# Work split over positions in quarters instead of halves around a 256-step recurrence

### What does this kernel compute?

```python
x = x + attention(layernorm(x), ctx, ctx)                      # 32 heads, 64 context rows
g = silu(layernorm(x) @ Wg.T) * (layernorm(x) @ Wu.T)           # int4 weights with scales, 512 -> 1792
x = x + g @ Wd.T
# recurrence over the 256 positions, 4 batches in parallel, state of 64 per batch
def step(carry, tgt):
    s, c, alpha = carry
    f = conv(alpha, conv_w)                                     # width 101 over 64 context rows
    e = va . tanh(enc_proj + s @ Wa_s.T + f @ Wa_f.T + ba)
    alpha = softmax(where(mask, e, -1e30))
    g = alpha @ hbatch
    y = tanh(g @ L_gy_w.T + L_gy_b + s @ L_sy.T) @ L_yy_w.T + L_yy_b
    s, c = lstm(tgt @ L_ys.T + s @ L_ss.T + g @ L_gs_w.T + L_gs_b, c)
    return (s, c, alpha), y
x = x + y(layernorm(x))
# 16 experts of width 56, the best 2 of each position weighted
x = x + einsum((silu(z @ g.T) * (z @ u.T)), d, w)               # z = layernorm(x), 512 -> 896 -> 512
```

### What does the change do?

The 256 positions are in four quarters of 64; a matmul of a feed-forward or expert tile has 4 x 64 = 256 moving columns, and gate and up of a tile share one bank. Ahead of the recurrence one quarter's feed-forward layer is computed (the attention of all positions is still there), and behind it one quarter's outputs, routing and expert layer. The other three quarters of each are background of the steps. The background has two queues, `main` (tiles and down products) and `side` (layer norms, gates input, outputs, routing), each paced by step numbers; a fill takes from one first and from the other if the first has nothing due. Units are counted in halves of 512 columns, and the separate matmul of 256 unused columns at the end of each step is part of the last fill. Rows of x in SBUF are laid out as pairs of batches. The low parts of the hidden tiles in the loop are computed by POOL instead of DVE. An expert tile's weights take one matmul instead of two: high and low parts are stacked on 48 partitions.

The diff, cut to TensorE's part and the schedule:

```diff
-NCH = 2
-CL = S // NCH
+NQ = 4
+QL = S // NQ
+QC = B * QL
+CL = S // 2
+NE3 = 48
...
+        def tile_bank(n):
+
+            return bank[3 + n % 2]
+
+        G = (None, 1, 50, 96)
+
+        def first_step(q, it):
+
+            return G[q] + (15 if q == 1 else 16) * it // 7
+
+        def down_step(q, p):
+
+            return first_step(q, IT0) + 7 * p
...
+        E = (158, 195, 227)
+
+        def expert_step(q, it):
+
+            return E[q] + 16 * it // 7
+
+        def expert_down(q, p):
+
+            return expert_step(q, IT1) + 4 * p
+
+        LN2 = (None, None, 2, 55)
+        GATES = (None, (38, 45), (101, 108), (155, 165))
+        Y = (68, 128, 196, S)
...
+        def paced(step):
+
+            while now[0] < step:
+                yield False
...
+        def merged(one, other):
+
+            while True:
+                done = next(one, None)
+                if not done:
+                    rest = next(other, None)
+                    if done is None and rest is None:
+                        return
+                    done = rest
+                yield done
...
+            pe.wait_ge(s["xl_ready"], 2)
+
+            shadow = chunk_steps(1, attention)
+            for it in range(IT0):
+                if it >= 2:
+                    pe.wait_ge(s["act_ready"], it - 1)
+                for w, lo in ((wg, 0), (wu, QC)):
+                    for kt in range(KT):
+                        for wi, xi in ((0, 0), (1, 0), (0, 1)):
+                            last = mm(bank[2 + it % 2][:, lo:lo + QC], w[wi][:, kt, it * P:(it + 1) * P], x_part[0][xi][:, kt, :],
+                                      start=(kt == 0 and wi + xi == 0), stop=(kt == KT - 1 and xi == 1))
+                        if w is wg and kt == 2 or w is wu and kt in (0, 2):
+                            next(shadow, None)
+                last.then_inc(s["gu_done"], 1)
...
+            def down_front(p):
+
+                for it in range(IT0):
+                    if p == 0 and (it == 0 or it >= IT0 - 3):
+                        pe.wait_ge(s["inter_done"], max(it + 1, IT0 - 3))
+                    for ii, wi in ((0, 0), (0, 1), (1, 0)):
+                        last = mm(bank[6 + p][:], i_part[ii][:, it, p * P:(p + 1) * P], wd[wi][:, it, :],
+                                  start=(it == 0 and ii + wi == 0), stop=(it == IT0 - 1 and ii == 1))
+                last.then_inc(s["down_done"], 1)
...
+            setup(1)
+            transposes(10, bank[0])
+            down_front(0)
+            setup(2)
+            transposes(11, bank[1])
+            down_front(1)
+            gates_front(0)
+            gates_front(1)
...
+            HALF_UNIT, UNIT = 1, 2
+
+            def gate_up_tile(q, it):
+                n, t = q * IT0 + it, first_step(q, it)
                 unit = 0
-                for w, bk in ((wg, bank[3 + n % 2]), (wu, bank[5 + n % 2])):
+                for w, lo in ((wg, 0), (wu, QC)):
                     for kt in range(KT):
                         for wi, xi in ((0, 0), (1, 0), (0, 1)):
-                            yield from due(t + unit // 6)
-                            if unit == 0 and it >= 2:
+                            yield from paced(t + unit // 12)
+                            if unit == 0:
                                 pe.wait_ge(s["act_ready"], n - 1)
-                            last = mm(bk[:], w[wi][:, kt, it * P:(it + 1) * P], x_part[xi][:, kt, :],
+                                if q > 1 and it < 2:
+                                    pe.wait_ge(s["x_added"], 2 * q - 1 + it)
+                                if it == 0:
+                                    pe.wait_ge(s["xl_ready"], 2 * q + 2)
...
                                       start=(kt == 0 and wi + xi == 0), stop=(kt == KT - 1 and xi == 1))
                             unit += 1
                             if unit == 24:
                                 last.then_inc(s["gu_done"], 1)
-                            yield True
-
-            def down_rows(b, tiles, w, inter, t, pace):
+                            yield HALF_UNIT
+
...
+            def main_work():
+                for q in range(1, NQ):
+                    for it in range(IT0):
+                        yield from gate_up_tile(q, it)
+                    for p in range(2):
+                        yield from down_rows(tile_bank(p), p, IT0, wd, (q + 1) * IT0, down_step(q, p))
+                for q in range(NQ - 1):
+                    for it in range(IT1):
+                        yield from expert_tile(q, it)
+                    last_tile = TILES + q * IT1 + IT1 - 1
+                    for p in range(2):
+                        yield from down_rows(tile_bank(last_tile - 1 + p), p, IT1, w1d, last_tile + 1, expert_down(q, p))
...
+            def router(q):
+
+                for p in range(2):
+                    for kt in range(KT):
+                        last = mm(router_bank(q)[:, p * NE:(p + 1) * NE], xr[p][:, kt, :], gwT[:, kt, :], start=(kt == 0), stop=(kt == KT - 1))
+                        if p == 1 and kt == KT - 1:
+                            last.then_inc(s["lg_done"], 1)
+                        yield UNIT
...
+            def prelude(q):
+                work = outputs(q)
+                for unit in range(3):
+                    yield from paced(prelude_step(q, 'outputs') + 2 * unit // pace(q))
+                    if unit == 0:
+                        pe.wait_ge(s["hist_done"], (q + 1) * QL)
+                        pe.wait_ge(s["kept"], (q + 1) * QL)
...
+                    next(work)
+                    yield 2 * UNIT
...
+                yield from next_input(2)
+                yield from gates_input(1)
+                yield from next_input(3)
+                yield from prelude(0)
+                yield from expert_routing(0)
+                yield from gates_input(2)
+                yield from prelude(1)
+                yield from gates_input(3)
+                yield from expert_routing(1)
+                yield from prelude(2)
+                yield from expert_routing(2)
+
+            side, main = side_work(), main_work()
+            side_first, main_first = merged(side, main), merged(main, side)
...
-            def fill(units, rest=512):
-
-                for _ in range(units):
-                    if not next(work, False):
-                        keep_busy(rest)
+            credit = [0]
+
+            def fill(units, order, rest=512):
+
+                credit[0] += units
+                while credit[0] > 0:
+                    spent = next(order, 0)
+                    if not spent:
+                        spent = min(credit[0], UNIT)
+                        keep_busy(rest * spent // UNIT)
+                    credit[0] -= spent
...
-                fill(1, 384)
+                fill(UNIT, main_first, 384)
...
-                fill(2)
+                fill(2 * UNIT, side_first)
...
-                fill(2)
+                fill(2 * UNIT, side_first)
...
-                fill(1)
-                keep_busy(256)
+                fill(UNIT + HALF_UNIT, side_first)
...
+            pe.wait_ge(s["f_added"], 6)
+            for _ in outputs(3):
+                pass
+            pe.wait_ge(s["u_ready"], 4)
+            for p in range(2):
+                mm(bank[6 + p][:], uT[:, 1, p * P:(p + 1) * P], lyy, start=True, stop=True).then_inc(s["yy_done"], 1)
+            for p in range(2):
+                transposes(ln4(3, p), bank[p])
+            pe.wait_ge(s["xT_ready"], ln4(3, 1) + 1)
+            for _ in router(3):
+                pass
+            pe.wait_ge(s["x1_low"], 8)
+
+            def end_tile(it):
+
+                if it >= 4:
+                    pe.wait_ge(s["upped"], 3 * IT1 + it - 3)
+                for w, lo in ((w1g, 0), (w1u, QC)):
                     for kt in range(KT):
-                        last = nc.tensor.transpose(bank[6 + (b + 1) % 2][:, kt * P:(kt + 1) * P], xn[:, n % 2, kt * P:(kt + 1) * P], ident[:])
...
+                        for wi, xi in ((0, 0), (1, 0), (0, 1)):
+                            last = mm(end_bank(it)[:, lo:lo + QC], w[wi][:, kt, it * P:(it + 1) * P], x1_part[3][xi][:, kt, :],
+                                      start=(kt == 0 and wi + xi == 0), stop=(kt == KT - 1 and xi == 1))
+                last.then_inc(s["gu_done"], 1)
+
+            def weigh_tile(it):
+
+                if it >= 2:
+                    pe.wait_ge(s["act_ready"], TILES + 3 * IT1 + it - 1)
+                expert_weights(it, end_weights(it), 3)
+
+            for it in range(2):
+                end_tile(it)
+            pe.wait_ge(s["wsel_ready"], 4)
+            for _ in turn_weights(3):
                 pass
-            pe.wait_ge(s["wT_low_ready"], 2)
-            pe.wait_ge(s["xl_ready"], 4 * B)
-            gate_up(2 * IT0 + IT1, IT1, w1g, w1u, x1_part[1], wT[1])
-            down(2 * IT0 + 2 * IT1, IT1, w1d, 5 * B)
+            end_tile(2)
+            pe.wait_ge(s["wT_low_ready"], 4)
```

(216 more changed lines are left out.)

1443 lines of the change are left out of this document (658 added, 785 removed).

### What did one profiled run look like?

One profiled execution on the slowest core, in us unless ns is written; L12 is line 12 of the kernel. 1 busy time (PEld: TensorE's weight loads), 2 busy tenths in 40 slices (PEclk: granted clock), 3 DMA queues, 4 the chain that ended last, 5 costly groups with the idle time before them and its releaser, 6 DMA issues.

```text
span 1597.3 us, 41881 instructions
## 1 busy us (share of the span) xinstructions
PE 1482.6 (93%) x16879; PEld 868.7 (54%) x16879; DVE 944.2 (59%) x4417; ACT 536.7 (34%) x2043; POOL 248.4 (16%) x671
## 2 busy tenths in 40 slices
PE   5455999899999999999999999999999999999889
PEld 3342555455555555666655565655555555555443
DVE  4998455346666665655566656656666555555522
ACT  2352322133333333333344433333333333333311
POOL 3344233000111100101112101110001000000201
PEclk9657999999999999999999989989989999999979
DMA  8522000000000000000011100000000000000000
GB/s 322 190 93 55 1 1 0 1 1 2 2 3 2 2 14 2 2 2 2 2 48 56 33 2 2 2 2 2 2 2 2 8 22 2 2 2 2 2 1 27
DMA packets 18871, 36.78 MB, mean 23 GB/s; under 512 B 7796, under 2 KB 11043, under 8 KB 18676
## 3 DMA queue, kind: packets, MB, share of 16 engines
q1 hardware_dynamic: 18676, 34.10, 6.2%
HBM read 32.00 MB, written 2.10 MB: 21 GB/s over the span
## 4 chain that ended last, share of the span: by engine, by line
PE 85%; DVE 9%; issue 3%; ACT 1%; POOL 1%; SPq 1%; DMA 0%; POOLq 0%; DVEq 0%; ACTq 0%
PE bank L1617 16%; PE bank L1690 10%; PE bank L1633 8%; PE bank L1665 6%; PE bank L1348 6%; PE bank L1464 5%; PE bank L1479 4%; PE bank L1639 4%; PE bank L1363 3%; PE bank L1446 3%; PE bank L1581 3%; PE bank L1647 3%; PE bank L1674 2%; PE bank L1653 2%; PE bank L1440 2%
## 5 line engine op out<-in xcount | busy, mean ns | idle before, releaser
L1617 PE MATMUL bank<-krep,identb 128*128 128x512 f16 (+2 forms) x1170 | 333.5, 362 | 0.0
L1690 PEld LDWEIGHTS bank<-krep,uh 128*128 128x128 f32 x1020 | 139.8, 197 | 97.0 <-DVE krep L962 96.4
L1690 PE MATMUL bank<-krep,uh 128*128 128x128 f32 x1020 | 186.5, 307 | 4.4 <-DVE krep L962 4.3
L544 POOL TENSOR_TENSOR sscale<-ex,rinv 128x8 f32<-128x8 f32 x256 | 50.8, 199 | 658.6 <-DVE rinv L947 658.6
L1237 ACT ACTIVATE xs<-gat 64x8 f32<-64x8 f32 x255 | 52.9, 207 | 262.0 <-DVE gat L958 262.0
L1223 ACT ACTIVATE vbd<-bank 128x128 f16<-128x128 f32 x256 | 70.9, 277 | 204.1 <-PE bank L1633 204.1
L542 POOL COPY sscale<-s 64x4 f32<-64x4 f32 x256 | 65.6, 256 | 392.3 <-DVE s L977 392.3
L1228 ACT ACTIVATE eh<-bank,nmx 128x8 f16<-128x8 f32 x256 | 68.5, 267 | 171.4 <-PE bank L1656 171.4
L962 DVE TENSOR_TENSOR krep<-inv,ahn 128x128 f32<-128x128 f32 x510 | 123.9, 284 | 0.0
L1665 PEld LDWEIGHTS bank<-eh,krep 128*128 128x128 f16 x2048 | 68.9, 96 | 100.6 <-ACT eh L1228 99.2
L944 DVE TENSOR_TENSOR el<-ex,eh 128x8 f16<-128x8 f32 x256 | 42.8, 167 | 122.3 <-ACT ex L1229 122.1
(11 more groups left out here) (253 smaller groups left out, 3142.5 us busy)
## 6 DMA issues: line engine op xcount, KB each, us to landing
wbig<-d_gate_qT SPq DMA_DIRECT2D x4, 896.0 KB, 9.9
wbig<-d_up_qT SPq DMA_DIRECT2D x4, 896.0 KB, 20.8
wbig<-d_down_qT SPq DMA_DIRECT2D x1, 3584.0 KB, 30.5
d_out<-x_sb SPq DMA_DIRECT2D x8, 256.0 KB, 2.0
sscale<-d_gate_sT SPq DMA_DIRECT2D x2, 896.0 KB, 8.4
interT<-d_gate_sT SPq DMA_DIRECT2D x2, 896.0 KB, 14.9
sscale<-d_up_sT SPq DMA_DIRECT2D x2, 896.0 KB, 4.2
interT<-d_up_sT SPq DMA_DIRECT2D x2, 896.0 KB, 4.4
```

Of the source, the lines that this page charges most:

```text
L1617: mm(bank[7][:, 0:n], identb[:], hg2[:, 0].rearrange("p h g -> p (h g)")[:, 0:n], start=True, stop=True)
L1690: mm(bank[0][:, 0:P], uh[:, h, :], qv[:, h, :, :], start=False, stop=False, skip_group_check=True)
```

### What were the times without the change?

| what | value |
|---|---|
| time, median of 3 | 1607.23 us (1607.16 to 1607.55) |
| profiled execution, its own time | 1599.05 us |
| its span in the trace | 1597.3 us |
| TensorE matmul (PE) busy | 1482.6 us (93%) |
| VectorE (DVE) busy | 944.2 us (59%) |
| ScalarE (ACT) busy | 536.7 us (34%) |
| GpSimd (POOL) busy | 248.4 us (16%) |
| from 40 to 160 us: PE / DVE busy | 65.6 / 107.3 us |
| from 200 to 240 us: PE / DVE busy | 37.1 / 21.7 us |
| chain that ended last | PE 85%, DVE 9%, issue 3% |

### Faster or slower?

Change in run time: -5.7%.

The changed kernel takes 1518.65 us (median, 1515.37 to 1525.02) against 1607.39 us measured beside it: a ratio of 0.943, 95% interval 0.939 to 0.946. The profiled execution has a span of 1516.8 us against 1597.3 us, 80.5 us less.

A forecast was written before the change was run, and what follows sets the result against it. TensorE was taken to bound both ends and the chain of dependent work the steps. The sum was 1607 - 36 - 23 - 37 + 18 = 1529 us; predicted 1530 us, between 1500 and 1575 us.

The forecast's parts named there:

- Gate and up ahead of the recurrence: Front tiles: TensorE is the limit, 84 us of matmuls become 42 and the attention stays; minus 36 us.
- From the front tiles to the first step: The 65 us up to the first step hold down products, layer norms, gate inputs of half the rows; minus 23 us.
- The steps: Recurrence: moved work fits unused matmuls without another step; three half-size slow stretches and smaller, more frequent instructions cost plus 18 us.
- Behind the last step: End: 33 us of outputs, norms, routing, 42 of tiles, 23 of down products shrink to about 24, 22, 15; minus 37.
- The way to a slower kernel that I had named: Steps: all fall to 5.6 us instead of 4.6, adding up to 250 us, up to 1770 us; slower: chance 0.06.

### Why was the prediction right in its sum and wrong in three of its terms?

The main cause of the gain is that halved work at both ends moved into slots of the recurrence that TensorE had filled with unused matmuls. The trace shows the two sides of it: 24.8 us were saved between the front tiles and the first step, 46.1 us behind the last step, and 0.4 us ahead of both, 71.3 us in all, while the unused matmuls went from 1170 to 685 and the steps did not get longer (1170.9 to 1161.7 us). That the moved matmuls are free on TensorE was shown by taking 1260 real ones out of the steps, about twice what had been moved in, with 808 unused ones in their place: the steps then took 1167.9 us, at the upper edge of the 1156.4 to 1167.9 us that four traces with all of them show.

**Gate and up ahead of the recurrence: forecast -36 us, measured -4.5 us.** This is the step that failed. I had said that TensorE is the limit there: at the 0.25 us that a tile matmul took at the end, 336 of them are 84 of the 122.6 us; half of that goes, and about 39 us of attention stay as they are. Two groups of TensorE in the stretch, gate and up and the product of the attention's probabilities with the values (busy us, mean ns | idle before), before and after:

```profile
L1348 PE MATMUL bank<-xT,wbig 128*128 128x512 f16 x335 | 83.2, 394 | 0.0
L1329 PE MATMUL bank<-vbd,sscale 128*128 128x34 f32 x128 | 16.4, 274 | 2.4 <-ACT sscale L1064 2.4
```

```profile
L1566 PE MATMUL bank<-xT,wbig 128*128 128x256 f16 x332 | 54.8, 322 | 0.0
L1518 PE MATMUL bank<-vbd,interT 128*128 128x34 f32 x128 | 22.5, 332 | 14.6 <-ACT interT L1203 14.6
```

Half the columns took 28 us off gate and up and not 42, at a granted clock of 0.78 instead of 0.96; the unchanged matmuls of attention and its transposes went from 45.2 to 56.6 us; and TensorE's idle time in the stretch grew from 8 to 20 us. (The busy times of groups overlap.) The number of gate and up matmuls hardly decides the length: with a third of them the changed kernel took 112.7 us, with twice as many, as many columns as before, 117.1 us, and with its own number 118.1 us (115.1 to 116.4 us in three more traces), at clocks of 0.68, 0.97 and 0.78. What stays the same in all of them is the attention of the second half, three of its steps to a tile, passed between TensorE, VectorE, ScalarE and GpSimd in program order. Whether this chain alone holds the stretch up, or the lower clock that came with fewer matmuls and lengthened the attention's own, stays open: no run has half the columns at the high clock. The high busy share of PE (114 of 122 us before) misled me.

**From the front tiles to the first step: forecast -23, measured -24.8 us.** Half the down products, layer norms and gate inputs took about 60% of the time.

**The steps: forecast +18, measured -9.2 us.** I had priced three stretches of outputs and routing in place of one, each at half of what the one cost, and smaller, more frequent instructions. The sum was loose: the one stretch had 9 steps in 50 us instead of 11, which is 9 us; three halves in place of it are 4.5 us more, and the rest of the 18 stood on no row. In the changed kernel the pace of 9 steps does not occur at all. These are its windows with the lowest clock (length, busy us and count of the tanh of each step, PEclk, DMA share, GB/s); all others between 300 and 1450 us have 11 steps:

```profile
700.00:750.00 50.00, 3.06 (x11) 0.90 0.01 2
1100.00:1150.00 50.00, 2.77 (x10) 0.90 0.05 12
```

The place of the work counted for more than its amount. GpSimd now does its background item of a step where VectorE is idle or reads a bank. With that item back behind the reciprocal of the softmax sum, the kernel took 1553.94 us, 35.3 more, and in the trace the steps took 1205.4 us, 43.7 more, of which 29.4 us stand in one 8-element addition of VectorE that in 59 steps takes about as long as GpSimd's instruction beside it. The kernel before had this collision too, if rarely, since the low parts of its hidden tiles in the steps were VectorE's and only those of the inputs GpSimd's: its line for the same addition reaches 1150 ns, with a GpSimd instruction of 1.15 us next to it, and the line of after never exceeds 168 ns. Five of the 255 additions of before were stretched, four of them between 1000 and 1050 us, in the very stretch whose 9 steps I had priced; all five account for 4.7 us (47.3 us of this line before, 42.6 after):

```profile
L958 DVE TENSOR_TENSOR gat<-g,rs x255: 156/167/1150, 330.7 to 1496.4; 128x8 f32<-128x8 f32 x128
```

```profile
L1117 DVE TENSOR_TENSOR gat<-g,rs x255: 166/167/168, 305.2 to 1462.1; 128x8 f32<-128x8 f32 x128
```

What the move of the hidden tiles' low parts from VectorE to GpSimd is worth by itself was not tested. No trace shows the steps longer than before; whether they got shorter is open. With the part of the program in the steps unchanged, four traces (the changed kernel, the two with other matmuls ahead of the recurrence, the one with the routing moved) show 1161.7, 1156.4, 1164.5 and 1167.9 us, and of the kernel before there is one trace, 1170.9 us, of the fastest of its executions.

**Behind the last step: forecast -37, measured -46.1 us.** The tiles (-20.3) and the down products with the store (-9.3) came as forecast. The outputs and the routing were mis-sized: from 33.3 to 16.8 us instead of to 24. With the routing put back in front of the first tiles they took 21.5 us, so 4.7 us of the miss are the new order, which hides the turn of the routing weights behind the first two tiles, and the other 2.5 us are that half the rows cost nearer to half the time than I had allowed. The expert tiles' weights in one matmul instead of two were not tested by themselves.

So -36, -23, +18 and -37 stood for -4.5, -24.8, -9.2 and -46.1, and the first tiles started 4.1 us later, for which no term stood (1.6 to 4.6 us in the traces of its edits): -78 forecast, -80.5 in the traces. The sum was near by luck: a miss of 31.5 us on the front tiles met misses of 27.2 us in the steps and 9.1 us at the end. The medians differ by 88.7 us; the 8 us beyond the traces are not located: the traced execution of before was its fastest (1599.05 us), so the stages may understate the gain by that much. The way to a slower kernel that I had named, every step at the pace of the slowest stretch of before (9 steps in 50 us), did not occur: no window of 50 us between 300 and 1450 us of the changed kernel has fewer than 10 steps.

### What carries over to other kernels?

Where a loop that is limited by a chain of dependent work is kept busy with unused matmuls, move real ones into it until the slots are used up. Here they were free on TensorE, and what the move cost was decided by where in a step the other engines do their share. Before counting on matmuls taken out of a stretch, ask what else sets its length: a busy share of 94% did not say so here, with another chain woven in, and a run with fewer matmuls did. Read the granted clock with it, since the matmuls that stay can take longer. When GpSimd and VectorE both work in a chain, try GpSimd's instructions beside those of VectorE that read a bank or beside its waits.
